# Second low-rank term with the small chunk's high and low parts in one tile

## Chip, cores and metric

The kernel runs on one core of a Trainium2 chip. The metric is the device time of one execution, in microseconds (us).

## The reference

```python
def _fused_linear(x, W, qa, qb, scale, w):
    out = x @ W.T
    a = jnp.einsum('th,krh->tkr', x, qa)
    b = jnp.einsum('tkr,khr->tkh', a, qb)
    mix = jnp.einsum('tkh,tk->th', b, w)
    return out + scale[None, :] * mix
...
def expert(muW, gW, gqa, gqb, gs, uW, uqa, uqb, us, dW, dqa, dqb, ds, w):
    xe = x + w @ muW.T
    gate = jax.nn.silu(_fused_linear(xe, gW, gqa, gqb, gs, w))
    up = _fused_linear(xe, uW, uqa, uqb, us, w)
    return _fused_linear(gate * up, dW, dqa, dqb, ds, w)
...
x = x + attention(xn) + ffn(xn)      # xn = layernorm(x)
```

There are 8 experts (F), each with 8 x 8 low-rank rows (K x R); 4,096 tokens; a width of 256; and I = 176 gated rows per expert. The second low-rank term is the `a` of the down projection, from `gate * up`.

## The kernel before

The main stage walks 64 steps: 8 experts by 8 blocks of 512 tokens. Products are formed from a high part (fp32r) and the rest, a low part, in three passes: high x high, high x low, low x high. The 176 gated rows lie in two chunks, 128 rows and 48 rows. In step n TensorE does the gate and up products of step n, then the second low-rank term (`low_rank2`) and the down projection (`out`) of step n - 1; blocks of attention scores and their maxima stand between them. The gated rows of step n - 1 are scaled by GpSimd (`h * srep`), rounded to the high part by ScalarE, and their low part is subtracted by GpSimd (`rest_h`), all while TensorE works on step n. The result of `low_rank2` is weighted by VectorE, rounded, and put into rows 64 to 127 of the second chunk's tiles, where `out` reads it.

Of the kernel before, what the change touches and what calls it, by code (L numbers as in the profile page):

```python
# [14 lines left out]
F32 = mybir.dt.float32  # L15
# [3 lines left out]
ALU = mybir.AluOpType  # L19
# [4 lines left out]
P = 128  # L24
# [12 lines left out]
IR = I - P  # L37
# [44 lines left out]
def three_passes(nc, out, w_hi, w_lo, x_hi, x_lo, start, stop):  # L82

    nc.tensor.matmul(out, w_hi, x_hi, start=start, stop=False)  # L84
    nc.tensor.matmul(out, w_hi, x_lo, start=False, stop=False)  # L85
    return nc.tensor.matmul(out, w_lo, x_hi, start=False, stop=stop)  # L86
# [309 lines left out]
def reached(eng, sem, value):  # L396

    if not isinstance(value, int) or value > 0:
        eng.wait_ge(sem, value)
# [393 lines left out]
def experts(nc, a, g):  # L793
# [5 lines left out]
    with ExitStack() as ctx:  # L799
# [4 lines left out]
        w = [None, sb("expert_w1", [P, WALL], F32R)]  # L804
# [7 lines left out]
        h = [sb(f"h{c}", [P, TT], F32) for c in range(2)]  # L812
        h_hi = [sb(f"eh_hi{c}", [P, TT], F32R) for c in range(2)]
        h_lo = [sb(f"eh_lo{c}", [P, TT], F32R) for c in range(2)]
        low_ps = psum("low_ps", [P, TT], F32)
# [13 lines left out]
        gu_done, gated, opened, product, scaled, h_rounded, h_ready = map(  # L829
            sem, "gu_done gated opened product scaled h_rounded h_ready".split())  # L830
        low2_done, weighted2, low2_rounded, low2_ready = map(sem, "low2_done weighted2 low2_rounded low2_ready".split())
# [5 lines left out]
        WDS = lambda c, m: slice(WX + WS + (c * 3 + m) * P, WX + WS + (c * 3 + m + 1) * P)  # L837
        lo = lambda sl: slice(sl.start + WE + (P if sl.start >= WX else 0), sl.stop + WE + (P if sl.start >= WX else 0))
        IRP = 64
# [57 lines left out]
        with nc.Block() as block:  # L897
# [348 lines left out]
            def _(act):  # L1246
                def round_h(n, c, rows):
                    act.wait_ge(scaled, 2 * n + c + 1)
                    reached(act, out_done, 2 * n)
                    nc.scalar.activation(h_hi[c][rows], h[c][rows], ACT.Copy).then_inc(h_rounded, 1)  # L1250
# [15 lines left out]
                def round_low(n):  # L1266
                    act.wait_ge(weighted, n + 1)
                    for pair, hi in ((gate_pair, GATE), (up_pair, UP)):
                        nc.scalar.activation(pair[hi], low[hi], ACT.Copy).then_inc(low_rounded, 1)  # L1269
# [17 lines left out]
                def step(e, t, ws, first, last):  # L1287
                    n, q = 8 * e + t, t // 2
                    quad = 4 * e + q

                    def attend(at):
                        if at not in GROUP_AT[t % 2]:
                            return
                        group = GROUP_AT[t % 2][at]
                        pair, j = group // 5, group % 5
                        if group == 0:
                            reached(act, mixed, quad)
                        act.wait_ge(scored, NGROUP * quad + group + 1)
                        if j < 4:
                            o = prob[:, 2 * pair + j // 2, (j % 2) * TT:(j % 2 + 1) * TT]  # L1300
                            nc.scalar.activation(o, s_ps[:], ACT.Exp, scale=SCALE).then_inc(exped, 1)  # L1301
                        else:
                            o = prob[:, 2 * pair:2 * pair + 2, 1024:P_W]
                            nc.scalar.activation(o, s_ps[:].rearrange("p (h t) -> p h t", h=2), ACT.Exp, scale=SCALE).then_inc(exped, 1)

                    if first:
                        round_low(0)
                    attend("x0a")
                    if not first:
                        round_h(n - 1, *HALVES[0])  # L1310
                    attend("x0b")
                    if not first:
                        round_h(n - 1, *HALVES[1])
                    copy_low(n)
                    attend("x1b")
                    if last and t == 1:
                        act.wait_ge(wo_in, 16)
                        nc.scalar.activation(wo_hi, wo_raw, ACT.Copy).then_inc(wo_rounded, 1)
                    attend("x2b")
                    if last and t >= 1:  # L1320
                        if t == 1:
                            act.wait_ge(wo_split, 1)
                        round_y(t - 1)
                    attend("L2")
                    if not first:
                        round_low2(n - 1)
                    act.wait_ge(gu_done, 3 * n + 1)
                    reached(act, h_ready, 2 * n)

                    nc.scalar.activation(h[0][:], gu_ps[0][:], ACT.Tanh, scale=0.5).then_inc(gated, 1)  # L1330
                    act.wait_ge(gu_done, 3 * n + 3)
                    reached(act, low2_ready, n)
                    nc.scalar.activation(h[1][0:IR], gu_ps[2][0:IR], ACT.Tanh, scale=0.5).then_inc(gated, 1)
                    attend("O0")
                    if t == 2 and not last:

                        reached(act, out_done, 2 * 8 * e)
                        round_cat(e + 1, 1 - ws)
                    attend("LR")
                    if not (last and t == B - 1):  # L1340
                        round_low(n + 1)
                    attend("O1")
                    if not last:
                        for p in ROUND_AT[t]:
                            round_piece(e + 1, 1 - ws, p)
# [16 lines left out]
            def _(pool):  # L1362
# [11 lines left out]
                def rest_h(n):  # L1374
                    for c, rows in HALVES:
                        pool.wait_ge(h_rounded, 2 * n + c + 1)
                        nc.gpsimd.tensor_tensor(h_lo[c][rows], h[c][rows], h_hi[c][rows].bitcast(F32), ALU.subtract).then_inc(h_ready, 1)  # L1377

                def split_output_weights():
# [80 lines left out]
            def _(pe):  # L1460
# [30 lines left out]
                    add(2, S_LO(4), up_cat, True).then_inc(gu_done, 1)  # L1491

                def low_rank2(n, ws, weights_out):
                    pe.wait_ge(h_ready, 2 * n + 2)
                    pe.wait_ge(weighted, weights_out)
                    for c in range(2):
                        last = three_passes(nc, low_ps[:], w[ws][:, WDS(c, 0)], w[ws][:, lo(WDS(c, 0))], h_hi[c][:], h_lo[c][:], c == 0, c == 1)
                    last.then_inc(low2_done, 1)

                def out(n, ws, m):  # L1500
                    reached(pe, added, 2 * n + m)
                    three_passes(nc, out_ps[:], w[ws][:, WDS(0, 1 + m)], w[ws][:, lo(WDS(0, 1 + m))], h_hi[0][:], h_lo[0][:], True, False)
                    pe.wait_ge(low2_ready, n + 1)
                    three_passes(nc, out_ps[:], w[ws][:, WDS(1, 1 + m)], w[ws][:, lo(WDS(1, 1 + m))], h_hi[1][:], h_lo[1][:],
                                 False, True).then_inc(out_done, 1)
# [52 lines left out]
                def step(e, t, ws, first, last):  # L1558
# [42 lines left out]
                    if not first:  # L1601
                        low_rank2(n - 1, wp, n + 1)
# [81 lines left out]
def lay_out(inputs):  # L1684

    k = {n.replace("L0_attn_", "at_").replace("L0_ffn_", ""): np.asarray(v) for n, v in inputs.items()}
    z = lambda *s: np.zeros(s, np.float32)
# [28 lines left out]
    for f in range(F):  # L1716
        gw, uw = k["gate_W"][f].T, k["up_W"][f].T
        low = np.concatenate([k["gate_qa"][f].reshape(K * R, C).T, k["up_qa"][f].reshape(K * R, C).T], 1)
        wx = chunks(np.concatenate([low, gw[:, :P], third(gw[:, P:], uw[:, P:]), uw[:, :P]], 1)).reshape(P, WX)
        qb = [k[n][f].transpose(0, 2, 1).reshape(K * R, -1) for n in ("gate_qb", "up_qb", "down_qb")]  # L1720
        ws = np.concatenate([qb[0][:, :P], third(qb[0][:, P:], z(64, IR)), qb[1][:, :P], third(z(64, IR), qb[1][:, P:])], 1)
        ws = np.concatenate([ws, ws], 0)
        dw, da = k["down_W"][f].T, k["down_qa"][f].reshape(K * R, I).T
        inner = np.concatenate([z(I, 64), da, dw], 1)
        wd = np.concatenate([inner, z(64 - IR, 3 * P), np.concatenate([z(64, P), qb[2]], 1)], 0)
        mu = k["mask_up_W"][f]
        mu = np.concatenate([mu, mu, mu], 1)
        spread = np.concatenate([pad(mu, 64), pad(mu, 32), pad(mu, 32)], 1)
        ex.append(np.concatenate([wx, ws, chunks(wd).reshape(P, WD), chunks(spread).reshape(P, WM)], 1))
        gs, us = k["gate_scale"][f][None], k["up_scale"][f][None]  # L1730
        sc.append(np.concatenate([gs[:, :P], third(gs[:, P:], us[:, P:]), us[:, :P], k["down_scale"][f][None]], 1)[0])
# [24 lines left out]
```

## Time and profile before

| | |
|---|---|
| median of 3 runs (lowest to highest) | 1399.06 us (1398.57 to 1401.02) |
| profiled execution's own time | 1401.3 us |
| its span in the profile | 1399.6 us |
| TensorE (PE) busy | 1303.2 us, 93% |
| VectorE (DVE) busy | 953.8 us, 68% |
| GpSimd (POOL) busy | 742.2 us, 53% |
| ScalarE (ACT) busy | 698.5 us, 50% |

A busy time is summed over the recorded instructions of an engine. Matmuls are pipelined, so the record of one overlaps the next, and how far apart two of them start says more of their cost than how long one is shown. PEld is the load of a matmul's weights. Behind an arrow stands what ended an engine's idle time.

### The profile page before, as it was taken

The numbers are of one execution on the slowest core, as the hardware profiler recorded it, in microseconds if no ns is written. First come the engines' busy times: TensorE is split into PE (matmuls) and PEld (weight loads), VectorE is DVE, ScalarE is ACT, GpSimd is POOL, SyncE is SP. The second block draws the span as 40 slices with busy tenths as digits, with TensorE's granted clock in tenths as the row PEclk, the third lists the DMA queues.
The fourth block names the chain that finished last, engine by engine and source line by source line (L and its number), as shares of the span: only waits on it lengthen the run. The fifth ranks groups of instructions, "written<-read, shape, count | busy, mean of one in ns | idle before, by whom it ended". The sixth has DMA issues, their size and how long they took to land.

```text
span 1399.6 us, 25366 instructions
## 1 busy us (share of the span) xinstructions
PE 1303.2 (93%) x6528; PEld 884.1 (63%) x6528; DVE 953.8 (68%) x2301; ACT 698.5 (50%) x1187; POOL 742.2 (53%) x787
## 2 busy tenths in 40 slices
PE   6996999589999999999999999999999999988996
PEld 5785777256666666666666666666666666656664
DVE  6884777556766677677667766776776667756544
ACT  4554455245555445555555555554554545545442
POOL 1433222236665655555566656565666655576663
PEclk9998999789999999999999999999999999999998
DMA  5876122223233332332233333233322333233442
GB/s 183 260 244 193 40 70 78 76 69 96 81 101 102 97 87 92 105 97 87 80 106 101 95 99 99 84 90 99 102 92 88 98 98 100 86 123 104 137 136 99
DMA packets 109482, 149.59 MB, mean 107 GB/s; under 512 B 18912, under 2 KB 56928, under 8 KB 108192
## 3 DMA queue, kind: packets, MB, share of 16 engines
q1 hardware_dynamic: 109344, 148.00, 35.0%
q8 instruction: 56, 0.92, 0.3%
q14 instruction: 82, 0.67, 0.2%
HBM read 109.40 MB, written 38.14 MB: 105 GB/s over the span
## 4 chain that ended last, share of the span: by engine, by line
PE 61%; DVE 4%; DMA 4%; issue 4%; ACT 3%; SPq 2%; POOL 2%; DVEq 0%; ACTq 0%; POOLq 0%
PE expert_gu L1478 8%; PE expert_gu L84 5%; PE y_ps L1554 5%; PE expert_gu L85 5%; PE expert_gu L86 5%; PE score_ps L1535 4%; PE low_ps L84 4%; PE low_ps L86 4%; PE low_ps L85 4%; PE expert_out L84 3%; PE max_ps L1520 3%; PE expert_out L86 3%; PE expert_out L85 3%; DMA piece_raw<-r_scr 3%; PE y_ps L1520 1%
## 5 line engine op out<-in xcount | busy, mean ns | idle before, releaser
L1434 POOL TENSOR_TENSOR h<-h,scalar_rep 128x512 f32<-128x512 f32 (+1 forms) x128 | 165.3, 1291 | 361.8 <-DVE h L1193 305.2
L1301 ACT ACTIVATE prob<-score_ps 128x512 f32<-128x512 f32 x256 | 152.8, 597 | 328.8 <-PE score_ps L1535 327.0
L1125 DVE CUSTOM_DVE_ANT_0 max_ps<-max_ps,causal_bf 128x384 f32<-128x384 f32 (+3 forms) x357 | 169.6, 475 | 114.6 <-PE max_ps L1520 100.6
L84 PE MATMUL expert_gu<-x_hi,expert_w 128*128 128x512 f32 x384 | 186.9, 487 | 2.8 <-issue 2.8
L1377 POOL TENSOR_TENSOR eh_lo<-h,eh_hi 128x512 fp32r<-128x512 f32 (+1 forms) x128 | 161.4, 1281 | 17.0 <-ACT eh_hi L1250 14.0
L86 PE MATMUL expert_gu<-x_hi,expert_w 128*128 128x512 f32 x384 | 151.6, 395 | 0.0
L85 PE MATMUL expert_gu<-x_lo,expert_w 128*128 128x512 f32 x384 | 151.4, 394 | 0.0
L1535 PE MATMUL score_ps<-q_stack,k_stack 99*128 99x512 bf16 (+3 forms) x512 | 124.5, 304 | 8.4 <-DMA q_stack<-row_max_t 3.6
L84 PE MATMUL expert_out<-eh_hi,expert_w 128*128 128x512 f32 x256 | 113.2, 442 | 15.7 <-DVE eh_lo L1084 15.3
L1520 PE MATMUL max_ps<-k_stack,q_stack 96*128 96x384 bf16 (+3 forms) x357 | 108.7, 305 | 14.1 <-DVE row_max L1125 12.6
L1520 PEld LDWEIGHTS max_ps<-k_stack,q_stack 96*128 96x128 bf16 x357 | 34.7, 97 | 121.3 <-DVE row_max L1125 62.0
L86 PE MATMUL expert_out<-eh_hi,expert_w 128*128 128x512 f32 x256 | 101.9, 398 | 0.0
L85 PE MATMUL expert_out<-eh_lo,expert_w 128*128 128x512 f32 x256 | 101.4, 396 | 0.0
L1089 DVE TENSOR_TENSOR y<-expert_out,y 128x512 f32<-128x512 f32 x128 | 88.2, 689 | 18.9 <-PE expert_out L86 17.9
L1410 POOL TENSOR_SCALAR_AFFINE_SELECT prob<-prob 128x256 f32<-128x256 f32 x256 | 95.0, 403 | 0.0
L1125 DVE CUSTOM_DVE_ANT_0 y_ps<-y_ps,causal_bf 128x512 f32<-128x512 f32 (+1 forms) x116 | 66.5, 573 | 37.1 <-PE y_ps L1520 35.9
L1371 POOL TENSOR_TENSOR gate_pair<-low,gate_pair 64x512 fp32r<-64x512 f32 x64 | 82.3, 1286 | 17.0 <-ACT gate_pair L1269 10.0
L1371 POOL TENSOR_TENSOR up_pair<-low,up_pair 64x512 fp32r<-64x512 f32 x64 | 81.9, 1279 | 8.9 <-POOL gate_pair L1371 7.6
L84 PEld LDWEIGHTS expert_gu<-x_hi,expert_w 128*128 128x128 f32 x384 | 74.9, 195 | 15.3 <-issue 8.9
L677 POOL TENSOR_TENSOR h_lo<-silu,h_hi 128x512 fp32r<-128x512 f32 x24 | 30.8, 1282 | 100.3 <-ACT h_hi L628 100.3
L86 PEld LDWEIGHTS expert_gu<-x_hi,expert_w 128*128 128x128 f32 x384 | 72.0, 188 | 16.6
L1250 ACT ACTIVATE eh_hi<-h 128x512 fp32r<-128x512 f32 (+1 forms) x128 | 76.6, 622 | 11.4 <-issue 7.7
(209 smaller groups left out, 3211.5 us busy)
## 6 DMA issues: line engine op xcount, KB each, us to landing
soft_rep<-sw_scr SPq DMA_DIRECT2D x128, 128.0 KB
scalar_rep<-sw_scr SPq DMA_DIRECT2D x64, 256.0 KB, 3.5
qk_scr<-qk_split SPq DMA_DIRECT2D x64, 192.0 KB, 3.1
v_scr<-v_tok SPq DMA_DIRECT2D x8, 1024.0 KB, 4.0
v_stack<-v_scr SPq DMA_DIRECT2D x32, 256.0 KB, 3.2
y_scr<-low SPq DMA_DIRECT2D x32, 256.0 KB, 2.1
q_stack<-qk_scr SPq DMA_DIRECT2D x64, 96.0 KB
k_stack<-qk_scr SPq DMA_DIRECT2D x64, 96.0 KB
```

What stands on the lines that cost most here:

```text
L84: nc.tensor.matmul(out, w_hi, x_hi, start=start, stop=False)
L85: nc.tensor.matmul(out, w_hi, x_lo, start=False, stop=False)
L86: return nc.tensor.matmul(out, w_lo, x_hi, start=False, stop=stop)
L1125: nc.vector.tensor_tensor_reduce(out=bank[:, 0:wd], in0=bank[:, 0:wd], in1=g["causal_bf"][:, TT - wd:TT], scale=1.0, scalar=NEG, op0=ALU.a ...
L1301: nc.scalar.activation(o, s_ps[:], ACT.Exp, scale=SCALE).then_inc(exped, 1)
L1371: nc.gpsimd.tensor_tensor(pair[rest], low[hi], pair[hi].bitcast(F32), ALU.subtract).then_inc(low_ready, 1)
L1377: nc.gpsimd.tensor_tensor(h_lo[c][rows], h[c][rows], h_hi[c][rows].bitcast(F32), ALU.subtract).then_inc(h_ready, 1)
L1410: nc.gpsimd.affine_select(out=v, in_=v, compare_op=ALU.is_ge, fill=0.0, base=0, pattern=[[0, 2], [1, P]], channel_multiplier=-1).then_inc( ...
L1434: nc.gpsimd.tensor_tensor(h[c][rows], h[c][rows], srep[rows], ALU.mult).then_inc(scaled, 1)
L1478: return nc.tensor.matmul(gu_ps[m][:], w[ws][0:rows, weights], x[0:rows], start=False, stop=stop)
L1520: nc.tensor.matmul(bank[:, 0:(blk + 1) * P], q_st[slot][0:KS, hd, blk * P:(blk + 1) * P], k_st[slot][0:KS, hd, 0:(blk + 1) * P], start=Tru ...
L1535: last = nc.tensor.matmul(s_ps[:, at:at + TT - i * P], k_st[slot][0:KM, hd, i * P:(i + 1) * P], q_st[slot][0:KM, hd, i * P:TT], start=True ...
```

## The change

For the second chunk, GpSimd writes the low part of the 48 rows twice: first into rows 64 to 111 of the tile that holds the high part, then into the low tile as before. The weights get a second copy of the chunk's 48 rows in rows 64 to 111. The second chunk of the low-rank term is then two products, high weights and low weights, each with the combined tile. The counts of `h_ready` go from two to three per step; `low_rank2` waits for the first two, `out` for the third.

```diff
@@ ScalarE, step
-                    reached(act, h_ready, 2 * n)
+                    reached(act, h_ready, 3 * n)
@@ GpSimd
                 def rest_h(n):
                     for c, rows in HALVES:
                         pool.wait_ge(h_rounded, 2 * n + c + 1)
+                        if c == 1:
+                            pool.wait_ge(h_ready, 3 * n + 1)
+                            nc.gpsimd.tensor_tensor(h_hi[c][IRP:IRP + IR], h[c][rows], h_hi[c][rows].bitcast(F32), ALU.subtract).then_inc(h_ready, 1)
+                            pool.wait_ge(h_ready, 3 * n + 2)
                         nc.gpsimd.tensor_tensor(h_lo[c][rows], h[c][rows], h_hi[c][rows].bitcast(F32), ALU.subtract).then_inc(h_ready, 1)
@@ TensorE
                 def low_rank2(n, ws, weights_out):
-                    pe.wait_ge(h_ready, 2 * n + 2)
+                    pe.wait_ge(h_ready, 3 * n + 2)
                     pe.wait_ge(weighted, weights_out)
-                    for c in range(2):
-                        last = three_passes(nc, low_ps[:], w[ws][:, WDS(c, 0)], w[ws][:, lo(WDS(c, 0))], h_hi[c][:], h_lo[c][:], c == 0, c == 1)
-                    last.then_inc(low2_done, 1)
+                    three_passes(nc, low_ps[:], w[ws][:, WDS(0, 0)], w[ws][:, lo(WDS(0, 0))], h_hi[0][:], h_lo[0][:], True, False)
+
+                    nc.tensor.matmul(low_ps[:], w[ws][:, WDS(1, 0)], h_hi[1][:], start=False, stop=False)
+                    nc.tensor.matmul(low_ps[:], w[ws][:, lo(WDS(1, 0))], h_hi[1][:], start=False, stop=True).then_inc(low2_done, 1)
 
                 def out(n, ws, m):
                     reached(pe, added, 2 * n + m)
                     three_passes(nc, out_ps[:], w[ws][:, WDS(0, 1 + m)], w[ws][:, lo(WDS(0, 1 + m))], h_hi[0][:], h_lo[0][:], True, False)
+                    pe.wait_ge(h_ready, 3 * n + 3)
                     pe.wait_ge(low2_ready, n + 1)
@@ layout of the weights
-        wd = np.concatenate([inner, z(64 - IR, 3 * P), np.concatenate([z(64, P), qb[2]], 1)], 0)
+        again = np.concatenate([inner[P:, 0:P], z(64 - IR, P)], 0)
+        wd = np.concatenate([inner, z(64 - IR, 3 * P), np.concatenate([again, qb[2]], 1)], 0)
```

## Rows read from the trace of the kernel before

**Rows 1.** Timeline of one step: start us, us busy, engine, instruction, idle before.
```profile
799.28 1.29 POOL L1371 TENSOR_TENSOR up_pair<-low,up_pair 64x512 fp32r<-64x512 f32 x1 [0.16 <-POOL gate_pair L1371]
...
800.73 2.54 POOL L1377 TENSOR_TENSOR eh_lo<-h,eh_hi 128x512 fp32r<-128x512 f32 x2 [0.17 <-ACT eh_hi L1250]
...
803.93 0.58 PE L84 MATMUL low_ps<-eh_hi,expert_w 128*128 128x512 f32 x1
...
804.35 0.40 PE L85 MATMUL low_ps<-eh_lo,expert_w 128*128 128x512 f32 x1
...
805.05 0.39 PE L85 MATMUL low_ps<-eh_lo,expert_w 128*128 128x512 f32 x1
```

**Rows 2.** Groups of TensorE, 400 to 1340 us: count, busy us, mean ns, idle before.
```profile
L84 PE MATMUL low_ps<-eh_hi,expert_w 128*128 128x512 f32 x110 | 51.7, 470 | 0.0
```

**Rows 3.** Waits, 400 to 1340 us: us in total, times, longest us.
```profile
POOL h L1434 <- DVE h L1193: 271.0, 55, 8.0
...
PE expert_out L84 <- DVE eh_lo L1084: 10.7, 3, 5.1
```

## Prediction

> Where the change acts, TensorE sets the pace. Its first product of the second low-rank term shows 0.0 us of idle time in 110 steps [rows 2], and products in a row start 0.70/3 = 0.233 us apart, although each is shown busy for 0.4 us [rows 1]. The change takes one such product out of each of the 64 steps: 64 x 0.233 = 14.9 us at most.
>
> It adds one GpSimd subtraction per step, about 1.29 us, and two waits of that engine for itself, about 0.16 us each [rows 1]. TensorE still waits for two subtractions only; the third comes behind them. Today the second ends at 800.73 + 2.54 = 803.27 us and the product that needs it starts at 803.93 [rows 1]: 0.66 us of slack, of which one self-wait takes 0.16. The removed product lies behind this wait, so the slack does not shrink further. The third result is needed only by the down projection, behind the products of this term and of others, more than a microsecond later. The remaining 1.45 us delay what GpSimd does next, but it then idles for the vector engine's product, 271.0/55 = 4.9 us on average [rows 3]. So nearly all of it vanishes there.
>
> The exception is the last expert, where GpSimd also normalizes the attention output and TensorE already waits 10.7 us in three long stalls [rows 3]. Such steps don't return their 0.23 us, and in one or two the extra subtraction lengthens the stall: I estimate 0.5 us lost saving and 2 us added. The sum is -14.9 + 0.5 + 2, about -12.4 us.
>
> The strongest way to slower: if GpSimd's idle gap were too short in most steps, the gated rows would come 1.45 - 0.66 = 0.8 us late in each, 64 x 0.8 = 51 us against 15 saved, some 1435 us.
>
> I predict 1386.5 us, range 1383.5 to 1391.5; faster by over 0.2% 0.89, within 0.2% 0.06, slower by over 0.2% 0.05.

## The result

The change makes the kernel faster, by about half of what was forecast.

| | before | after |
|---|---|---|
| median (lowest to highest of 9 runs each) | 1399.06 us (1396.15 to 1401.13) | 1393.96 us (1389.19 to 1396.75) |
| ratio to before, 95% interval | | 0.9952 (0.9937 to 0.9966) |
| profiled execution's own time | 1401.3 us | 1393.47 us |

The ratio is worth 1399.06 x 0.0048 = 6.7 us; the medians differ by 5.1 us, the two profiled spans by 7.9 us.

### The profile page after: what moved, and what is told of

Same layout as the page of the kernel before. It is cut to its first block, busy times and chain, and to the rows that moved or that the text cites. A ratio compares the mean times of both kernels' runs of the same rounds, so it can differ in the third digit from the quotient of the medians.

```text
span 1391.7 us, 25638 instructions
## 1 busy us (share of the span) xinstructions
PE 1289.2 (93%) x6464; PEld 872.1 (63%) x6464; DVE 948.2 (68%) x2301; ACT 698.5 (50%) x1187; POOL 826.1 (59%) x851
## 4 chain that ended last, share of the span: by engine, by line
PE 58%; DMA 5%; issue 5%; DVE 4%; SPq 3%; ACT 3%; POOL 2%; DVEq 0%; ACTq 0%; POOLq 0%
PE expert_gu L1482 8%; PE expert_gu L84 5%; PE expert_gu L86 5%; PE expert_gu L85 5%; PE score_ps L1541 4%; PE y_ps L1560 4%; PE expert_out L84 3%; PE max_ps L1526 3%; PE expert_out L86 3%; PE expert_out L85 3%; PE low_ps L84 3%; DMA piece_raw<-r_scr 3%; PE low_ps L85 3%; PE low_ps L86 3%; PE y_ps L1526 1%
## 5 line engine op out<-in xcount | busy, mean ns | idle before, releaser
L84 PE MATMUL expert_gu<-x_hi,expert_w 128*128 128x512 f32 x384 | 186.8, 487 | 2.5 <-issue 2.5
L1381 POOL TENSOR_TENSOR eh_lo<-h,eh_hi 128x512 fp32r<-128x512 f32 (+1 forms) x128 | 164.6, 1286 | 26.2 <-ACT eh_hi L1250 12.0
L84 PE MATMUL expert_out<-eh_hi,expert_w 128*128 128x512 f32 x256 | 112.6, 440 | 15.5 <-DVE eh_lo L1084 14.8
L1379 POOL TENSOR_TENSOR eh_hi<-h,eh_hi 48x512 fp32r<-48x512 f32 x64 | 82.0, 1282 | 6.1
L84 PEld LDWEIGHTS expert_gu<-x_hi,expert_w 128*128 128x128 f32 x384 | 74.9, 195 | 15.0 <-issue 8.6
```

## The profile after

The first part of the page: busy us, share of the span, instructions. TensorE lost 64 products. GpSimd gained 64 instructions and 826.1 - 742.2 = 83.9 us.

```profile
span 1391.7 us, 25638 instructions
...
PE 1289.2 (93%) x6464; PEld 872.1 (63%) x6464; DVE 948.2 (68%) x2301; ACT 698.5 (50%) x1187; POOL 826.1 (59%) x851
```

The products of the second low-rank term, groups of TensorE from 400 to 1340 us (line, engine, operation, tiles, shapes, count | busy us, mean ns | idle before). They answer to [rows 2]: five per step stand here, and only 0.2 us of idle time, one wait for GpSimd, is in front of the first.

```profile
L84 PE MATMUL low_ps<-eh_hi,expert_w 128*128 128x512 f32 x56 | 30.4, 544 | 0.2 <-POOL eh_hi L1379 0.2
...
L85 PE MATMUL low_ps<-eh_lo,expert_w 128*128 128x512 f32 x56 | 22.0, 394 | 0.0
L86 PE MATMUL low_ps<-eh_hi,expert_w 128*128 128x512 f32 x56 | 22.0, 394 | 0.0
L1502 PE MATMUL low_ps<-eh_hi,expert_w 128*128 128x512 f32 x56 | 22.0, 393 | 0.0
L1503 PE MATMUL low_ps<-eh_hi,expert_w 128*128 128x512 f32 x56 | 21.9, 392 | 0.0
```

The waits from 400 to 1340 us (us in total, times, longest us), first after, then before.

```profile
POOL h L1438 <- DVE h L1193: 188.0, 55, 6.3
...
PEld max_ps L1526 <- DVE row_max L1125: 56.9, 141, 1.8
...
PE max_ps L1526 <- DVE row_max L1125: 10.6, 14, 1.3
...
PE expert_out L84 <- DVE eh_lo L1084: 10.2, 3, 5.9
```

```profile
PEld max_ps L1520 <- DVE row_max L1125: 47.7, 125, 1.4
...
PE max_ps L1520 <- DVE row_max L1125: 5.5, 14, 1.0
```

Against [rows 3], GpSimd's wait for VectorE's product shrank by 271.0 - 188.0 = 83.0 us, 1.5 us in each of 55 steps: the added subtraction was taken up in this idle time, as forecast, and the stalls of `out` (L84) stayed (10.7 and 10.2 us). What grew is TensorE's wait for a maximum of VectorE, from 5.5 to 10.6 us for its products and from 47.7 to 56.9 us for the weight loads ahead of them.

Where that wait lies is read from the time between the low-rank products of successive steps (the start of `low_ps<-gate_cat`, one per step), taken from the two traces and compared interval by interval. The first 56 intervals, to the start of the last expert's own steps:

| intervals | before to after, us |
|---|---|
| 47 of 56 | -10.58 together, -0.225 each |
| the seven that hold step t = 6 of an expert | +0.46, +0.51, +0.46, +0.68, +0.64, +0.53, +0.81: +4.10 together |
| the two behind a turn of the loop over experts | +0.49 and -0.55 |
| all 56 | -6.54 |

Ahead of them the trace is 0.61 us shorter, behind them 0.69 us: 6.54 + 0.61 + 0.69 = 7.84, the difference of the spans.

So nearly every step gave back its product, and one step in eight (t = 6, the seventh of an expert) became longer. The timeline of that step in the second expert (start us, us busy), before and after:

```profile
521.88 1.28 POOL L1377 TENSOR_TENSOR eh_lo<-h,eh_hi 48x512 fp32r<-48x512 f32 x1
...
523.58 0.42 DVE L1118 TENSOR_TENSOR piece_raw<-piece_raw,piece_aux 64x256 f32<-64x256 f32 x1
...
524.04 0.69 DVE L1145 COPY low<-y_ps 128x512 f32<-128x512 f32 x1
...
524.75 0.39 PE L86 MATMUL low_ps<-eh_hi,expert_w 128*128 128x512 f32 x1
524.76 0.57 DVE L1125 CUSTOM_DVE_ANT_0 max_ps<-max_ps,causal_bf 128x384 f32<-128x384 f32 x1
525.24 0.14 DVE L1125 DVE_READ_ACCUMULATOR2_ANT row_max<- 128x1 f32 x1
...
525.44 0.39 PE L1520 MATMUL max_ps<-k_stack,q_stack 96*128 96x512 bf16 x1 [0.30 <-DVE row_max L1125]
```

```profile
519.74 1.28 POOL L1381 TENSOR_TENSOR eh_lo<-h,eh_hi 48x512 fp32r<-48x512 f32 x1
...
520.38 0.93 DVE L1118 TENSOR_TENSOR piece_raw<-piece_raw,piece_aux 64x256 f32<-64x256 f32 x1
...
521.31 0.39 PE L1503 MATMUL low_ps<-eh_hi,expert_w 128*128 128x512 f32 x1
521.34 0.69 DVE L1145 COPY low<-y_ps 128x512 f32<-128x512 f32 x1
522.06 0.57 DVE L1125 CUSTOM_DVE_ANT_0 max_ps<-max_ps,causal_bf 128x384 f32<-128x384 f32 x1
522.54 0.14 DVE L1125 DVE_READ_ACCUMULATOR2_ANT row_max<- 128x1 f32 x1
...
522.74 0.39 PE L1526 MATMUL max_ps<-k_stack,q_stack 96*128 96x512 bf16 x1 [1.04 <-DVE row_max L1125]
```

L1118 is VectorE's scaling of the next expert's last weights, in this step only. Before, GpSimd's second subtraction ends at 523.16 and the scaling starts at 523.58. After, the third one runs from 519.74 to 521.02, over the start of the scaling, which is shown for 0.93 us in place of 0.42 and ends 0.29 us behind the subtraction. The copy and the maximum follow, and the next block of scores waits for that maximum: 1.04 us of idle TensorE in place of 0.30. Over a whole run the scaling's duration (min/median/max ns) is, before and after:

```profile
L1118 DVE TENSOR_TENSOR piece_raw<-piece_raw,piece_aux x8: 423/423/423, 282.8 to 1185.2; 64x256 f32<-64x256 f32 x8
```

```profile
L1118 DVE TENSOR_TENSOR piece_raw<-piece_raw,piece_aux x8: 422/860/946, 282.2 to 1178.3; 64x256 f32<-64x256 f32 x8
...
  DMA piece_raw<-in_experts: 1.5, 2
```

The first of the eight prepares the first expert ahead of the steps; seven stand at t = 6. It is 0.84 to 0.95 us long in five of the seven. In the other two (+0.64 and +0.81) it lasts 0.42 us but starts late, as the last line says: 1.5 us of waiting, twice in all, for its weights.

Theory 1 was that VectorE's scaling and GpSimd's third subtraction get in each other's way; the rivals, that the weights land later, that the longer GpSimd program delays its later work, or that TensorE's own code makes the stall.

## The experiments

### The third subtraction held back

```diff
+                            if first_of is not None:      # e + 1 at t = 6, None elsewhere
+                                pool.wait_ge(piece_scaled, 2 * first_of + 2)
                         nc.gpsimd.tensor_tensor(h_lo[c][rows], ...).then_inc(h_ready, 1)
```

> The changed kernel, but in the seventh step of an expert (t = 6, the last expert left out) GpSimd starts its third subtraction only when VectorE has done the scaling of the next expert's last weights (64x256, all operands in SBUF). Theory 1, the two engines get in each other's way there: the scaling takes 0.42 us in all seven experts in place of 0.84 to 0.95 in five of them, the interval of TensorE around it loses some 0.5 us in those five, and the kernel ends 2 to 3 us under the changed one, near 1391.5. The interval does not get shorter than before the change, since VectorE's maximum behind the scaling then sets it. Theory 2, the weights land later or the code lies elsewhere: scaling and interval stay as in the changed kernel, and the time stays at 1394.

It took 1390.09 us, a ratio to before of 0.9931 (0.9913 to 0.9949), 1399.06 x 0.0021 = 2.9 us under the changed kernel's by the ratios, though the two intervals overlap. The profiled execution took the longest of the six (1394.01 us), no shorter than the changed kernel's (1393.47 us), so the trace is read step by step. Its timeline at that step, and the scaling over the run:

```profile
523.66 0.42 DVE L1118 TENSOR_TENSOR piece_raw<-piece_raw,piece_aux 64x256 f32<-64x256 f32 x1
...
524.16 1.27 POOL L1383 TENSOR_TENSOR eh_lo<-h,eh_hi 48x512 fp32r<-48x512 f32 x1 [1.24 <-DVE piece_raw L1118]
...
525.51 0.39 PE L1528 MATMUL max_ps<-k_stack,q_stack 96*128 96x512 bf16 x1 [0.54 <-DVE row_max L1125]
```

```profile
L1118 DVE TENSOR_TENSOR piece_raw<-piece_raw,piece_aux x8: 422/422/423, 282.6 to 1178.0; 64x256 f32<-64x256 f32 x8
```

All seven scalings take 0.42 us, and the seven intervals are as long as before the change (-0.00 to +0.04 us, +0.11 together). They do not get 0.23 us shorter: the removed product only lengthens the wait for the maximum, 0.54 us here against 0.30. The late data of two experts did not come back in this trace. Of the other intervals, one in the first expert was 2.98 us longer, once; its cause is open.

### GpSimd's half of the change alone

```diff
                         nc.gpsimd.tensor_tensor(h_lo[c][rows], ...).then_inc(h_ready, 1)
+                    pool.wait_ge(h_ready, 3 * n + 2)
+                    nc.gpsimd.tensor_tensor(h[c][IRP:IRP + IR], h[c][rows], h_hi[c][rows].bitcast(F32), ALU.subtract).then_inc(h_ready, 1)
+                    pool.wait_ge(h_ready, 3 * n + 3)
```

(on the kernel before; the counts of `h_ready` go by three, and a wait for itself stands before the second subtraction too)

> The kernel before, with GpSimd's half of the change alone: in all 64 steps a third subtraction of the same size behind the two, with the waits for itself, into rows that nobody reads; TensorE keeps its six products. Theory 1: the scaling at t = 6 goes from 0.42 to 0.85 to 0.95 us, TensorE's interval there grows by 0.4 to 0.5 us in each of seven experts, all other steps keep their length, and the kernel takes about 3.4 us more than before, near 1402.5. Theory 2, the longer GpSimd program delays its later work (scaling of the gated rows, masks) in most steps: many steps grow by 0.1 us or more, together over 6 us. Theory 3, the stall at t = 6 comes from TensorE arriving earlier or from the load alone: no change.

It took 1403.22 us, a ratio of 1.0028 (1.0015 to 1.0040), 3.9 us more than before by the ratio. The scaling:

```profile
L1118 DVE TENSOR_TENSOR piece_raw<-piece_raw,piece_aux x8: 422/852/939, 282.9 to 1188.1; 64x256 f32<-64x256 f32 x8
```

The seven intervals of t = 6 grew by 0.43 to 0.52 us, 3.31 us together; the 47 plain ones changed by -0.24 us in sum. So the subtraction costs nothing in those other steps, which speaks against a delay of GpSimd's later work, and it costs in this step with TensorE's products untouched. (In the profiled execution the stretch behind these intervals was 2.5 us shorter than before, so the two spans differ by 0.9 us only; what shortened it is open.)

### The scaling on GpSimd

```diff
@@ VectorE, step
-                    if t == 6 and not last:
-                        scale_third(e + 1)
@@ GpSimd, step, behind rest_h
+                        if t == 6:
+                            scale_third(e + 1)      # the same product, on nc.gpsimd, with a wait for itself behind it
```

> The changed kernel, but at t = 6 the scaling of the next expert's last weights is done by GpSimd, behind its third subtraction, and VectorE has no such instruction between the maxima. Theory 1: VectorE's chain from the scaling to the maximum that TensorE waits for was the limit, by the conflict in five experts, by late data in two, and at the bare length of the scaling for the rest; all seven intervals then keep the full 0.23 us that the other steps show, 0.7 to 1.0 us less each than in the changed kernel, and the kernel ends 5 to 6 us under it, near 1388.5. Theory 2, the stall has another source, as the load or TensorE's own code: the intervals at t = 6 stay 0.46 to 0.8 us longer than before the change.

It took 1385.40 us, a ratio of 0.9893 (0.9873 to 0.9913), 8.6 us under the changed kernel by the medians, more than the 5 to 6 us expected. The timeline at that step:

```profile
520.47 0.69 DVE L1145 COPY low<-y_ps 128x512 f32<-128x512 f32 x1
...
521.07 0.56 DVE L1125 CUSTOM_DVE_ANT_0 max_ps<-max_ps,causal_bf 128x384 f32<-128x384 f32 x1
...
521.37 0.73 POOL L1405 TENSOR_TENSOR piece_raw<-piece_raw,piece_aux 64x256 f32<-64x256 f32 x1
...
521.57 0.39 PE L1510 MATMUL low_ps<-eh_hi,expert_w 128*128 128x512 f32 x1
521.80 0.10 PEld L1533 LDWEIGHTS max_ps<-k_stack,q_stack 96*128 96x128 bf16 x1 [0.26 <-DVE row_max L1125]
```

The weights of the next scores now load 0.23 us behind the start of the last product. Six of the seven intervals are 0.57 to 0.72 us shorter than before the change, more than the 0.23 us expected: the removed product and about the scaling's 0.42 us. The seventh (+0.42) is one in which the weights landed late, 11.3 us behind its start. The 47 plain intervals gave 10.43 us, as in the changed kernel (10.58). The main outcome thus hangs on this one instruction of VectorE.

## Why the prediction was wrong

The forecast was 1386.5 us (1383.5 to 1391.5), a gain of 12.4 us; measured were 1393.96 us and, by the ratio, a gain of 6.7 us. The main cause of the outcome: every step loses a product of TensorE worth 0.23 us, and in one step of eight this is lost again, and more. In that step, the seventh of each expert but the last, VectorE scales the next expert's last weights, and TensorE's next block of scores waits for a maximum that VectorE takes behind this scaling. GpSimd's added subtraction runs over the scaling, which then took 0.84 to 0.95 us in place of 0.42 in five of seven experts. In the other two the weights for it landed late. A step is measured here from TensorE's last product of the first low-rank term to the same product of the next step; 56 such intervals stand ahead of the last expert's own steps. The seven with the scaling became 0.46 to 0.81 us longer.

- **TensorE sets the pace, and a product out of each step is worth 0.233 us.** Right for seven steps in eight: 47 of 56 intervals became shorter by 0.225 us on average. The shown 0.4 us of one product would have given twice as much; the distance between starts was the measure.
- **TensorE does not wait longer for the gated rows.** Right: 0.2 us of idle time in all in front of the first product, in 56 steps. The row that this was read from before the change counts 110 products, two in each of 55 steps, and not 110 steps; the reading stands.
- **GpSimd's added 1.45 us are taken up in its idle time.** Right as a matter of GpSimd's own queue: its wait for VectorE's product went from 271.0 to 188.0 us. With GpSimd's added subtraction alone, and TensorE's products as before, the 47 plain intervals changed by -0.24 us in sum.
- **"So nearly all of it vanishes there."** This step failed: it puts the cost of GpSimd's added time at almost nothing. It asked only when GpSimd's results are needed, not what else runs while GpSimd works. VectorE's scaling of 64x256 weights, both operands in SBUF, grew from 0.42 us to 0.84 to 0.95 us in five of seven experts. With the added subtraction held back until the scaling was done, it took 0.42 us in all seven, and TensorE's seven intervals fell from +4.10 us to +0.11 us against before (no weights landed late in that execution either); with the subtraction alone, six products kept, they grew by 3.31 us.
- **The saving at that step.** The sum counted 0.23 us there as in all others, and this failed too. With the conflict taken away the interval only went back to its old length: VectorE's chain of scaling, copy and maximum already set the pace in it. With the scaling moved to GpSimd, six of seven intervals were 0.57 to 0.72 us shorter than before the change. That makes 7 x 0.23 = 1.6 us not saved, and with the 4.10 us added 5.7 us in all, as much as the gap of 12.4 - 6.7. Of the 4.10 us, 2.64 stand in the five experts with the conflict and 1.45 in the two whose weights landed late. By the two profiled executions the gap is smaller, 12.4 - 7.8 = 4.6 us; there the stretches ahead of and behind the 56 intervals became 1.3 us shorter together.
- **The last expert returns 2.5 us less than its share** (0.5 us of saving lost and 2 us of longer stalls). Not settled: the stretch from its first own step to the end was 0.69 us shorter than before, but over five profiled executions, one each of the two kernels and of three variants, it ranged from 189.3 to 192.2 us, more than the term. The three stalls of the down projection up to 1340 us did not lengthen (10.7 us before, 10.2 us after).

The conflict itself is one that the Trainium skill states (SBUF — State Buffer, "Who interferes with whom" and "SBUF: two separate sides"): a VectorE instruction with two SBUF inputs contends with a GpSimd instruction that reads SBUF, and the later one blocks until the other has ended. The traces agree: in all five experts the scaling, started inside the subtraction, ended 0.28 to 0.29 us behind it (521.31 against 521.02 us in one). VectorE's maximum over 128x256 values in PSUM, with one operand in SBUF, kept its 0.43 us though it lay wholly inside the same subtraction (519.86 to 520.29 us).

Two of the seven experts lost their time another way: the weights for the scaling landed 10.5 and 10.7 us behind the start of the interval, in place of 8.3 to 9.0 in the other five. In both, a 16 KB packet of instructions, 0.99 and 0.92 us long, stands in the transfer record between the last packets of these weights. That it held them up is argued, not shown by a run, and such a packet alone does not decide it: before the change one ran from 7.91 to 8.80 us in the fourth expert, and the weights landed at 8.9 us. Whether the change brings the late landings is open too. With the subtraction held back, and with it alone, no scaling started more than some 0.1 us late; with the scaling moved to GpSimd, the weights landed late in two experts again (10.6 and 11.3 us).

## What to carry to other kernels

Before adding work to an engine with idle time, look at what the other engines run in that time, and not only at when its own results are needed: here 1.3 us of free GpSimd time cost VectorE 0.4 to 0.5 us in one step of eight. A saving per step is worth something only in the steps in which the engine that saves is the one that ends last; step by step intervals of the trace show which these are. Work that all engines meet once in eight steps, as the preparation of the next weights, hides in averages and decides such sums.

## What was not expected of the hardware

In the kernel before, the same conflict was already there and much longer, in another step. In the sixth step of an expert (t = 5) another VectorE instruction with both operands in SBUF (L1108) took 2.30 us, where it took 0.41 to 0.42 us elsewhere. It started 0.70 us into GpSimd's second subtraction (the two are shown merged), behind which four masking instructions of GpSimd (L1410) follow without a gap; it ended 0.28 us behind the last of these, and not behind the subtraction. After the change it took 0.97 to 1.04 us: the waits of GpSimd for itself leave some 0.07 us between its subtractions, and the instruction, which started during the second subtraction, did not wait for the end of the third, which itself took 1.34 us in place of 1.28. So in all seven experts a short pause between GpSimd's instructions let VectorE in, and a run without one did not. This was not wholly off the path: with the added subtraction and its waits alone, the seven intervals of that step became 0.07 to 0.11 us shorter, 0.62 us together, which fits it, though no run isolates it. Before, on VectorE and on GpSimd:

```profile
505.37 2.30 DVE L1108 TENSOR_TENSOR expert_w<-piece_raw,expert_w 64x256 fp32r<-64x256 f32 x1
```

```profile
503.41 2.53 POOL L1377 TENSOR_TENSOR eh_lo<-h,eh_hi 128x512 fp32r<-128x512 f32 x2 [0.63 <-ACT eh_hi L1250]
505.91 1.48 POOL L1410 TENSOR_SCALAR_AFFINE_SELECT prob<-prob 128x256 f32<-128x256 f32 x4
```

After, on the same two engines:

```profile
502.50 0.99 DVE L1108 TENSOR_TENSOR expert_w<-piece_raw,expert_w 64x256 fp32r<-64x256 f32 x1
```

```profile
501.92 1.29 POOL L1379 TENSOR_TENSOR eh_hi<-h,eh_hi 48x512 fp32r<-48x512 f32 x1
503.28 1.34 POOL L1381 TENSOR_TENSOR eh_lo<-h,eh_hi 48x512 fp32r<-48x512 f32 x1
```
